# Attention scores as three f32r products, the MLP's input by way of DRAM, and two waits of ScalarE placed later

**Trace summary.** One profiled execution on the slowest core, in us unless ns is written; L12 is line 12 of the kernel. 1 busy time (PEld: TensorE's weight loads), 2 busy tenths in 40 slices (PEclk: granted clock), 3 DMA queues, 4 the chain that ended last, 5 costly groups with the idle time before them and its releaser, 6 DMA issues.

```text
span 887.6 us, 16285 instructions
## 1 busy us (share of the span) xinstructions
PE 852.0 (96%) x6180; PEld 665.5 (75%) x6180; DVE 572.4 (64%) x1323; ACT 429.9 (48%) x966; POOL 228.9 (26%) x242
## 2 busy tenths in 40 slices
PE   6997999999999998999999999999999999999998
PEld 5876777777768685576877777877777777888887
DVE  4699999999999999553344443333343555545654
ACT  3313242424242445345667676657677785333442
POOL 3546555554646469200000000000000000100100
PEclk9898999999999999999999999999999999999999
DMA  8757746464555552103111101010140250000200
GB/s 332 179 128 228 189 129 158 126 155 136 145 148 146 138 156 64 56 29 107 44 54 43 54 20 46 20 46 20 52 167 11 97 198 3 0 0 13 72 0 36
DMA packets 45382, 83.11 MB, mean 94 GB/s; under 512 B 21549, under 2 KB 28205, under 8 KB 43390
## 3 DMA queue, kind: packets, MB, share of 16 engines
q1 hardware_dynamic: 40702, 80.31, 31.1%
q10 hardware_dynamic: 4608, 1.84, 0.9%
HBM read 72.43 MB, written 9.70 MB: 93 GB/s over the span
## 4 chain that ended last, share of the span: by engine, by line
PE 48%; ACT 3%; issue 1%; DVE 1%; DVEq 0%
PE bank L1955 9%; PE bank L1942 8%; PE bank L1810 8%; PE bank L1816 8%; PE bank L1906 5%; PE bank L1898 3%; PE bank L1927 3%; PE bank L1861 3%; PE bank L1847 2%; ACT smb L1376 1%; ACT pts L1384 1%; PE bank L1553 0%; PE bank L1914 0%; DVE lat_in L987 0%; DVE rows_y L990 0%
## 5 line engine op out<-in xcount | busy, mean ns | idle before, releaser
L954 DVE CUSTOM_DVE_ANT_0 smb<-bank,mask 112x487 f32<-112x487 f32 x128 | 78.1, 659 | 126.0 <-issue 126.0
L724 DVE TENSOR_TENSOR_SCAN scan<-bank,scan 128x448 f32<-128x448 f32 x128 | 131.9, 1071 | 4.5 <-POOL scan L578 3.0
L1559 PEld LDWEIGHTS bank<-xj,front 128*128 128x128 f32 x1024 | 121.1, 198 | 11.0 <-issue 9.1
L1559 PE MATMUL bank<-xj,front 128*128 128x112 f32 x1024 | 123.5, 282 | 2.2 <-POOL xj L566 2.2
L575 POOL TENSOR_TENSOR scan<-scan,ks 128x896 f32<-128x896 f32 x64 | 124.2, 1941 | 3.9 <-DMA scan<-v_scratch 3.6
L1376 ACT ACTIVATE smb<-smb,nmax 112x487 f32<-112x487 f32 x128 | 88.3, 692 | 64.2 <-DVE nmax L954 63.7
L552 POOL TENSOR_TENSOR small<-small,neghalf 112x1 f32<-112x1 f32 x24 | 13.4, 559 | 351.0 <-DVE small L990 259.8
L731 DVE TENSOR_TENSOR scan<-scan,bank 128x896 f32<-128x896 f32 x64 | 68.7, 1076 | 1.8 <-PE bank L1559 1.0
L566 POOL TENSOR_TENSOR xj<-tmp,xa 128x448 f32<-128x448 f32 x40 | 42.4, 1062 | 82.9 <-DVE tmp L693 82.9
L1384 ACT COPY pts<-bank 122x448 f32<-122x448 f32 x128 | 58.1, 535 | 0.0
L1176 ACT ACTIVATE bank<-ws 128x448 f32<-128x448 f32 x32 | 17.5, 548 | 81.8 <-DVE scan L724 67.3
(11 more groups left out here) (211 smaller groups left out, 1751.0 us busy)
## 6 DMA issues: line engine op xcount, KB each, us to landing
scan<-v_scratch SPq DMA_DIRECT2D x64, 448.0 KB, 6.0
cx<-in_ctxt SPq DMA_DIRECT2D x8, 750.0 KB, 4.8
raw_w<-in_wbig SPq DMA_DIRECT2D x4, 1024.0 KB, 8.0
w<-in_w SPq DMA_DIRECT2D x2, 2048.0 KB, 7.9
w<-in_w SPq DMA_DIRECT2D x1, 3328.0 KB, 10.5
tail<-in_wbig SPq DMA_DIRECT2D x3, 1024.0 KB, 8.8
front<-in_wbig SPq DMA_DIRECT2D x2, 1024.0 KB, 7.9
x_f<-in_x SPq DMA_DIRECT2D x8, 224.0 KB, 6.2
```

The costliest lines, as they stand in the source:

```text
L724: n = v.tensor_tensor_scan(flat, decay, flat, 0.0, ALU.mult, ALU.add)
L954: v.tensor_tensor_reduce(sm[r], bank[r][0:T, 0:NKEY], mask_b[b % 2][:, :], -1.0 / DH, 3e38, ALU.add, ALU.min, nmax[:, h:h + 1]).then_inc(s ...
L1559: i = t_.matmul(tiles(dst)[:, m, :], w[:, k, m * P:(m + 1) * P], x[:, k, :], start=k == 0, stop=k == NT - 1)
```

**Old kernel.**

- time, median of 3 runs: 893.66 us (892.36 to 894.75)
- the profiled execution: its time, its span: 889.38 us, 887.6 us
- TensorE busy: 852.0 us, 96%
- VectorE, ScalarE, GpSimd busy: 572.4, 429.9, 228.9 us
- granted TensorE clock, mean: 0.992
- L1898, the scores, in one attention: 4 groups of 4 heads, 8 records each
- part of the chain of waits that ended last: L1955, L1942, L1810, L1816: 9%, 8%, 8%, 8%

**Computes.**

```python
h = concat([context, x], axis=1)                 # 375 + 112 = 487 keys
q = (x @ q_w + q_b).reshape(8, 112, 16, 32)      # 16 heads of 32
k, v = split(h @ kv_w + kv_b)
attn = einsum('bkhd,bnhd->bhkn', q, k) / 32      # the scores
attn = softmax(where(mask, attn, -inf))
y = (attn @ v) @ out_w + out_b + x
y = rmsnorm(y) * postnorm_w                      # the MLP's input
out = gelu(y @ w1 + b1) @ w2 + b2 + x
```

**Change tried.** Scores of sequences 1 to 5 are made as three f32r products. ScalarE keeps keys with 488 columns instead of 487. GpSimd splits the keys (`keys_split`), VectorE the queries (`query_split`). The high parts of the keys lie where the MLP's input `h1` was kept, so the inputs of the first five sequences go to DRAM one by one (`store_h1`), and come back when the scores of sequence 5 are done (`load_h1`, issued in attention 6). To make room, 10 of the 16 blocks of `w1` are loaded early instead of 13, and the widened reciprocal sums share a buffer with `rows_y`. ScalarE's two waits for the second halves of `w1` and `w2` move from the last attention to the MLP's loop. Some semaphores are merged.

```diff
-W1_HELD = 13
+W1_HELD = 10
+SPLIT_FIRST, SPLIT_LAST = 1, B - 3
+H1_KEPT = B - 3
-        rwide = room_t.take("rwide", [T, C])
+        rwide = rows_y
+            def store_h1(b):
+                sp.wait_ge(s["h1_ready"], b + 1)
+                sp.dma_start(h1_scratch[b], h1_part[:, :, :]).then_inc(s["h1_moved"], 16)
+
+            def load_h1():
+                sp.wait_ge(s["s_done"], (SPLIT_LAST + 1) * NT)
+                sp.wait_ge(s["h1_moved"], 16 * H1_KEPT)
+                for b in range(H1_KEPT):
+                    sp.dma_start(h1[:, :, b * T:(b + 1) * T], h1_scratch[b]).then_inc(s["h1_moved"], 16)
...
                 if real(b + 2):
                     load_context(b + 2)
+                if b >= 2:
+                    store_h1(b - 2)
                 load_latents(b)
...
+                if b == SPLIT_LAST + 1:
+                    load_h1()
...
+            def keys_split(b, n):
+                p, at = b % 2, 2 * ((b - SPLIT_FIRST) * NT + n)
+                pool.wait_ge(s["kv_kept"], b * NPC + n + 1)
+                if b == SPLIT_FIRST and n == 0:
+                    pool.wait_ge(s["lat_stored"], 16 * B)
+                    pool.wait_ge(s["latc_stored"], 16 * B)
+                g.tensor_copy(kt_hi[p][:, n, :], kt[p][:, n, :]).then_inc(s["kt_split"], 1)
+                pool.wait_ge(s["kt_split"], at + 1)
+                g.tensor_tensor(kt_lo[p][:, n, :], kt[p][:, n, :], kt_hi[p][:, n, :].bitcast(F32),
+                                ALU.subtract).then_inc(s["kt_split"], 1)
+
             for b in range(B):
+                split = SPLIT_FIRST <= b + 1 <= SPLIT_LAST
+                if split:
+                    keys_split(b + 1, 0)
+                    keys_split(b + 1, 1)
+                if b:
+                    rstd(3, b - 1)
+                if split:
+                    keys_split(b + 1, 2)
+                    keys_split(b + 1, 3)
                 latents_and_bias(b)
-                rstd(3, b)
+            rstd(3, B - 1)
...
+            def query_split(b):
+                at = 2 * (b - SPLIT_FIRST)
+                dve.wait_ge(s["qt_ready"], 1 + NT if b < Q_FIRST[1] else NQ)
+                wait(dve, "s_done", b * NT)
+                v.tensor_copy(q_hi[:, :, :], queries(b)).then_inc(s["q_split"], 1)
+                dve.wait_ge(s["q_split"], at + 1)
+                v.tensor_tensor(q_lo[:, :, :], queries(b), q_hi[:, :, :].bitcast(F32), ALU.subtract
+                                ).then_inc(s["q_split"], 1)
...
                 group_max(b, 3)
+                if b and b + 1 <= SPLIT_LAST:
+                    query_split(b + 1)
                 if real(b + 2):
                     context_low(b + 2)
                 inverse_sums(b)
+                if b == 0:
+                    query_split(1)
...
-                act.wait_ge(s["w1_loaded"], 32)
-                act.wait_ge(s["w2_loaded"], 32)
                 hidden(0, 1, 1, first=True)
...
             h1_high(2)
+            act.wait_ge(s["w1_loaded"], 32)
+            act.wait_ge(s["w2_loaded"], 32)
             with act.Fori(2, NF // 2) as i:
...
-                for r in range(HG):
-                    p = r * DH
-                    i = t_.matmul(bank[r][0:T, 0:NKEY], queries(b)[p:p + DH, k, :], kt[b % 2][p:p + DH, k, :],
-                                  start=True, stop=True)
+                if SPLIT_FIRST <= b <= SPLIT_LAST:
+                    pe.wait_ge(s["q_split"], 2 * (b - SPLIT_FIRST + 1))
+                    pe.wait_ge(s["kt_split"], 2 * ((b - SPLIT_FIRST) * NT + k + 1))
+                    for q, c in ((q_hi, kt_hi), (q_hi, kt_lo), (q_lo, kt_hi)):
+                        for r in range(HG):
+                            p = r * DH
+                            i = t_.matmul(bank[r][0:T, 0:PAD], q[p:p + DH, k, :], c[b % 2][p:p + DH, k, :],
+                                          start=q is q_hi and c is kt_hi, stop=q is q_lo)
```

More of the change, by code:

```diff
@@ L77, in build @@
         latc_scratch = dram("latc_scratch", (B, P, NT, T))
+        h1_scratch = dram("h1_scratch", (H1_KEPT, P, NT, T))
         early_scratch = dram("early_scratch", (P, 2, C))
@@ L189, in build @@
                    view("qb", TAIL + 4 * WORDS - Q_COUNT[1] * NT * T, [P, NT, Q_COUNT[1] * T])]
+        room_q = Room(qa_at + Q_COUNT[0] * NT * T, TAIL + 4 * WORDS - Q_COUNT[1] * NT * T)
+        q_hi = room_q.take("q_hi", [P, NT, T], F32R)
+        q_lo = room_q.take("q_lo", [P, NT, T], F32R)
+        h1_part = room_q.take("h1_part", [P, NT, T])
+        assert TAIL + W1_HELD * NT * P <= qa_at + Q_COUNT[0] * NT * T
         kt, vv, cx, cx_hi, cx_lo = ([None, None] for _ in range(5))
@@ L201, in build @@
         context_buffers(0, room_e, room_e)
-        kt[0] = room_f.take("kt0", [P, NT, NKEY])
+        kt_at = [room_f.at, None]
+        kt[0] = room_f.take("kt0", [P, NT, PAD])
         vv[0] = room_f.take("vv0", [P, NKT, C])
@@ L211, in build @@
         q_rows = view("q_rows", lt_at, [T, C])
-        kt[1] = room_s.take("kt1", [P, NT, NKEY])
+        kt_at[1] = room_s.at
+        kt[1] = room_s.take("kt1", [P, NT, PAD])
+        kt_lo = [view(f"kt_lo{p}", kt_at[p], [P, NT, PAD], F32R) for p in range(2)]
         vv[1] = room_s.take("vv1", [P, NKT, C])
@@ L219, in build @@
         h1_at = room_t.at
-        h1 = room_t.take("h1", [P, NT, ROWS])
+        kt_hi = [room_t.take(f"kt_hi{p}", [P, NT, PAD], F32R) for p in range(2)]
+        assert h1_at + NT * ROWS <= room_t.at
+        h1 = view("h1", h1_at, [P, NT, ROWS])
         lat_in = room_t.take("lat_in", [T, C])
@@ L268, in build @@
             ruk_ready rkp_ready y1_ready y_ready gmean gcen gsq gvar gsd grstd yn_ready
-            ya_ready yg_ready wo_ready x2_ready row_stats2 ve2 rstd2 x2n_ready xcT_ready xc_ready sxc_ready xk_ready
+            ya_ready yg_ready wo_ready x2_ready row_stats2 rstd2 x2n_ready xcT_ready xc_ready sxc_ready xk_ready
             kkp_ready rrp_ready kk_ready ffn_ready rrt_ready ffg lat_ready latT_ready latc_ready
-            lat_stored latc_stored row_stats1 ve1 rstd1 init_pool init_dve wmix_loaded
+            lat_stored latc_stored row_stats1 rstd1 init_pool init_dve wmix_loaded
             wsplit_hi wsplit cx_loaded0 cx_loaded1 cx_hi_ready cx_ready kv_ready kv_kept qp_ready qt_ready
-            mask_loaded0 mask_loaded1 mask_eq pad_ready s_done masked probs pt_ready pt_kept pvh rinv early_moved early_made early_kept ri_ready ri_kept
-            q_rows q_rows_kept ao_ready lt_hi_ready lt_ready lq_loaded lq_hi_ready lq_ready op_ready lat_back latob_ready x1_ready ve3 rstd3 x1n_ready h1T_ready h1_ready
+            mask_loaded0 mask_loaded1 mask_eq pad_ready s_done masked probs pt_ready pt_kept pvh rinv kt_split q_split h1_moved early_moved early_made early_kept ri_ready ri_kept
+            q_rows q_rows_kept ao_ready lt_hi_ready lt_ready lq_loaded lq_hi_ready lq_ready op_ready lat_back latob_ready squares3 rstd3 x1n_ready h1T_ready h1_ready
             w1_loaded w2_loaded b1_loaded b2_loaded lat_back0 lat_back1 lat_back2 lat_back3 latb2_ready hp_ready
@@ L549, in rstd @@
             def rstd(n, b):
-                pool.wait_ge(s[f"ve{n}"], b + 1)
+                if n == 3:
+                    pool.wait_ge(s["squares3"], 2 * b + 2)
+                else:
+                    pool.wait_ge(s[f"row_stats{n}"], 3 * b + 3)
                 buf = small[n - 1]
@@ L659, in norm_start @@
                 v.bn_stats(stats[n - 1][:, :], src[:, :]).then_inc(s[f"row_stats{n}"], 1)
-                dve.wait_ge(s[f"row_stats{n}"], 2 * b + 1)
+                dve.wait_ge(s[f"row_stats{n}"], 3 * b + 1)
                 v.memset(waiter[:, n - 1:n], 0.0)
                 v.bn_aggr(mv[n - 1][:, :], stats[n - 1][:, :]).then_inc(s[f"row_stats{n}"], 1)
-                dve.wait_ge(s[f"row_stats{n}"], 2 * b + 2)
+                dve.wait_ge(s[f"row_stats{n}"], 3 * b + 2)
                 v.tensor_scalar(small[n - 1][:, 0:1], mv[n - 1][:, 1:2], EPS_LN, None, ALU.add
-                                ).then_inc(s[f"ve{n}"], 1)
+                                ).then_inc(s[f"row_stats{n}"], 1)
             def norm_end(n, dst, src, done, b):
@@ L962, in inverse_sums @@
                 wait(dve, "ri_ready", b)
+                wait(dve, "h1T_ready", b)
                 v.tensor_copy(rwide[:, :].rearrange("t (h d) -> t h d", h=NH),
@@ L986, in rms_start @@
                 dve.wait_ge(s["latob_ready"], b + 1)
-                v.tensor_tensor(x1[:, :], bank[7][0:T, :], lat_in[:, :], ALU.add).then_inc(s["x1_ready"], 1)
-                dve.wait_ge(s["x1_ready"], b + 1)
+                v.tensor_tensor(x1[:, :], bank[7][0:T, :], lat_in[:, :], ALU.add).then_inc(s["squares3"], 1)
+                dve.wait_ge(s["squares3"], 2 * b + 1)
                 wait(dve, "h1T_ready", b)
                 v.tensor_tensor_reduce(rows_y[:, :], x1[:, :], x1[:, :], 1.0 / C, EPS_RMS, ALU.mult, ALU.add,
-                                       small[2][:, 0:1]).then_inc(s["ve3"], 1)
```

(26 more changed lines are left out.)

**Outcome.** About level: a run takes 0.39% less time than it did.

The kernel after the change took 890.12 us (median of 22 runs, 886.28 to 895.33), the kernel before 894.38 us in as many runs (889.67 to 897.45). The medians lie 4.26 us apart. The recorded ratio of the two, which differs a little from the ratio of these medians, is 0.9961 with a 95% interval of 0.9946 to 0.9976: faster by about 3.5 us, 0.39%.

A forecast was written before the change was run, and what follows sets the result against it. TensorE was taken to bound the kernel where the change acts. From 893.66 us, 3.6 for shorter score groups came off and 0.5 for the first query split was added: 890.5 us, range 888.6 to 893.9.

The forecast's parts named there:

- TensorE bounds the kernel where the change acts: Attentions 3 and 4: TensorE is busy 87.68 of 87.70 us, so its savings should reach the end unless a new wait opens.
- A group goes from 1.01 to between 0.8 and 0.9 us, 3.6 us for 20: Scores on TensorE: three f32r rounds plus array filling replace 1.01 us; likeliest gain 0.18 us a group, 3.6 for 20.
- The first split of queries costs 0.5 us once: Ahead of the second sequence's scores: the split must wait for the last query bias, losing about 0.5 us, once.
- VectorE's slack of 1.68 us ahead of the sums carries about 1.1 us of splitting: Widened sums, ready at 530.71, used at 532.39: two query operations of 448 columns, about 1.1 us, fit in the slack.
- GpSimd has room for the keys: Key splitting goes to GpSimd, busy 3.78 of 87.70 us; key pieces are kept long before their scores.
- Storing five MLP inputs and loading them back has room: Transfers of 224 KB each, stored and loaded back, have an attention of room.
- Moving ScalarE's waits gives nothing, as TensorE is fed from work in hand: ScalarE's wait for late weights is 0.67 us; moving it gains nothing; w1's larger late part is read only in the loop.
- The strongest way to a slower kernel, f32r products that don't run as closely abreast: Scores: f32r products overlap less, say 1.2 us a group, adding 0.2 to each of 20; with the 0.5, 898 us.

**Why the prediction was right, and where it missed.**

The main cause of the measured outcome: in the five attentions with split scores TensorE was busy for all but 0.1 us of 208, and the change made its 20 groups of scores shorter (a group is the scores of four heads, which run side by side on 32 rows of the array each). The groups took 20.33 us before and 17.08 after. With float32 products put back and everything else of the change kept, they took 20.35 us and the gain was gone (895.01 us against 895.47 before). With a fourth product added to each head's scores, the way from the first scores to the last turning of the sums grew by 4.35 us, 0.218 us a group: what a group costs reaches the end in full.

- *TensorE bounds the kernel where the change acts, read from a stretch in which it was busy for 87.68 of 87.70 us.* Held. The stretch that was read holds the end of attention 2 and stops 9.6 us short of the end of attention 4, but over all five attentions the picture is the same, 207.88 of 208.00 us.
- *A group goes from 1.01 to between 0.8 and 0.9 us, 3.6 us for 20.* The mechanism held, and a group takes 0.86 us. The products gave 3.25 us, less than the 3.6. Another 0.4 us came from their neighbours on TensorE (the weighted sums, the key and value products). These were as much shorter with float32 products put back, and why is open. That the five attentions gained 3.65 us together, so near to 3.6, is luck.
- *The first split of queries costs 0.5 us once.* The mechanism was right and the size a little off: TensorE waited 0.88 us there, and the stretch grew by 0.76 us. The wait for ScalarE's query bias and VectorE's two operations (0.39 and 0.63 us) lie one behind the other. With sequence 1 left in float32 the attention took 313.38 us in place of 313.48, so that sequence gains nothing from being split.
- *VectorE's slack of 1.68 us ahead of the sums carries about 1.1 us of splitting.* Held: 0.97 us went, 0.72 were left.
- *GpSimd has room for the keys.* Held: its busy time in the five attentions rose from 9.5 to 40.6 us, and TensorE never waited for it.
- *Storing five MLP inputs and loading them back has room.* Held: the stretch in which they come back, the attentions of sequences 6 and 7 up to the turning of the sums, took 65.8 us before and after.
- *Moving ScalarE's waits gives nothing, as TensorE is fed from work in hand.* This step failed. The prediction judged the wait by its 0.67 us in the kernel before, and the larger late part of w1 by its first reader, each by itself. It missed that the MLP's input leaves its PSUM bank behind that wait, and that TensorE needs the bank for the last output projection. In the kernel before TensorE lost 0.27 us there, and the move gives them back. Put back into the kernel after, the waits stood for 3.15 us, because 6 blocks of w1 come late in place of 3. TensorE idled 2.52 us and its clock fell: 4.2 us in all, more than the whole gain. Without the move the change would have gained nothing: from the first scores of sequence 0 to the end that kernel took 477.37 us in its trace, the kernel before 476.59 and the kernel after 473.41.
- *The strongest way to a slower kernel, f32r products that don't run as closely abreast.* It didn't come about: the second round of four starts 0.28 to 0.32 us after the first and the third 0.22 us after the second, even with the products of a head listed one behind another (0.88 us a group).

The sum was 3.6 - 0.5 = 3.1 us. The traces show 3.65 - 0.76 = 2.89 in attention and 0.27 at the last projection, 3.2 us. That the sum comes so close is in part luck: the 0.4 us of the neighbours made up for the products, and the 0.27 us of the waits for the larger cost of the first split. The timed runs show 3.5 us with an interval of 2.1 to 4.8, which holds the 3.2. What the first block does beside that, the traces can't say: up to the first scores it took 411.06 us in the one trace of the kernel before, and 412.75 to 418.38 in those of the kernel after and its variants.

A round is one f32r product of each of the four heads, side by side. The Trainium skill, page "TensorE: Matmul & The Clock Gate", section "Back-to-back issue gap", gives N / 2.4 + 2.5 ns as the gap of a single isolated matmul at full clock, which makes an estimate of 206 ns for 488 columns. The trace agrees roughly: the fourth round, added to each group, cost 218 ns.

**What to carry to other kernels.**

A shorter instruction on an engine that never idles is worth its saving times its count (3.25 us here), and a stretch cut at two marks on that engine shows it to within some tenths of a microsecond, where whole executions scatter by several. A wait on an engine that isn't the bottleneck is priced by what stands behind it in that engine's order, here a copy that frees a PSUM bank for TensorE: 0.67 us of wait cost TensorE 0.27 us, and once the same change made the transfer larger, 3.15 us of wait cost 4.2. Splitting an operand for the first use right after it is made puts the split on the critical path: here the first of the five split sequences gained nothing.

**What the runs showed of the hardware.**

- Products on different quarters of the array (32 rows each) overlap, whichever order the program lists them in. Three products of one head, then three of the next, took 0.88 us for all twelve; round by round over the heads they took 0.86 us. The first products of all four heads start within 30 to 35 ns in the trace, before any second product. The Trainium skill, page "TensorE: Matmul & The Clock Gate", section "The mechanism", says that matmuls keep strictly to program order in start and end, and only loads of weights are pulled ahead. By that rule the third product of a head would hold up the next head, and a group would take nine rounds of 0.22 us, an estimate of 2.0 us. The trace does not agree, and the measurement decides: 0.88 us.
- After 2.5 us without work TensorE came back at the lower of its two clocks, 1.2 in place of 2.4 GHz: products of 512 columns started 0.43 us apart in place of 0.23. It was back at the higher one 3.1 us later. The idle time of 2.5 us so made the stretch up to the end 4.2 us longer, 1.5 of them by the lower clock.
- An f32r round of four heads on 32 rows each costs 0.218 us for 488 columns, nearly the 0.229 us that a product of 488 columns on all 128 rows took in the kernel before, on the mean of twelve. One float32 product of each of four heads costs 1.02 us, between three f32r rounds (0.86) and four (1.08).
